# PSUM banks and the order of scores in a two-head causal attention stage

## The diff under test

The transposed groups rotate over three banks, 7, 4 and 5. The value products and the spread sums use bank 6 alone, so the values of a tile wait for the `finish` of the tile before. Tiles 0 to 3 (at most one bank of scores per head) alternate between the two banks of each head, and the scores of tile t run one step earlier; from tile 4 on the order of scores is the old one, and step 3 has no scores. At the start of a pair the scores of tiles 0 and 1 are issued ahead of the value projections, and ScalarE takes the first two exponentials ahead of the copies of the projected values. The transposes of the second head of tile 0 and of the first head of tile 1 (u = 1 and 2) wait for those copies, since banks 4 and 5 hold the projected values until then.

```diff
@@ -611,10 +611,14 @@
             else:
                 eng.wait_ge(evac_d, it * NDV + dve_g.index(g) + 1)
 
-        SB, GB = [0, 2], [4, 5]
+        SB, GB = [0, 2], [7, 4, 5]
         AHEAD = 5
-        YB = [6, 7]
-        BIAS = m.ps[:, YB[1], 0:1]
+        YB = 6
+        BIAS = m.ps[:, YB, 0:1]
+
+        def score_bank(t, h):
+            return SB[h] + (t % 2 if t < 4 else 0)
+
         with nc.Block() as block:
             @block.sync
             def _(sp):
@@ -651,13 +655,15 @@
 
                 def scores(it, t):
                     w = P * (t + 1)
-                    if t:
+                    if t >= 4:
                         pe.wait_ge(shifted, it * U + 2 * t)
+                    elif t >= 2:
+                        pe.wait_ge(shifted, it * U + 2 * t - 2)
                     for a in range(0, w, HALF):
                         b = min(w, a + HALF)
                         for h in range(2):
                             r = slice(h * HD0, (h + 1) * HD0)
-                            ins = nc.tensor.matmul(m.ps[:, SB[h] + a // HALF, 0:b - a],
+                            ins = nc.tensor.matmul(m.ps[:, score_bank(t, h) + a // HALF, 0:b - a],
                                                    m.qT[r, t * P:(t + 1) * P], m.kT[r, a:b], start=True, stop=True)
                     ins.then_inc(scores_done, 1)
 
@@ -665,18 +671,19 @@
                     pe.wait_ge(proj_ready, it * 2 + 2)
                     pe.wait_ge(keys_ready, it * 2 + 2)
                     scores(it, 0)
+                    scores(it, 1)
 
                 def pair_turn(it, more):
                     def turn(u):
                         h = u % 2
                         pe.wait_ge(probs_ready, it * U + u + 1)
-                        if u == 0:
-                            pe.wait_ge(vproj_ready, it * 2 + 2)
+                        if u in (1, 2):
+                            pe.wait_ge(vproj_ready, it * 2 + u)
                         for g in of[u]:
-                            copied(pe, g - 2, it)
+                            copied(pe, g - 3, it)
                             _, k0, k1 = groups[g]
                             for k in range(k0, k1):
-                                ins = nc.tensor.transpose(m.ps[:, GB[g % 2], (k - k0) * P:(k - k0 + 1) * P],
+                                ins = nc.tensor.transpose(m.ps[:, GB[g % 3], (k - k0) * P:(k - k0 + 1) * P],
                                                           m.prob[:, u % 4, k * P:(k + 1) * P], m.ident[:])
                             ins.then_inc(turned_a if g % 2 == 0 else turned_b, 1)
 
@@ -685,25 +692,26 @@
                             for g in of[u]:
                                 copied(pe, g, it)
 
-                        if it or t >= 2:
-                            pe.wait_ge(y_ready, it * NT + t - 1)
-                        elif t == 1:
+                        if it or t >= 1:
+                            pe.wait_ge(y_ready, it * NT + t)
+                        else:
                             pe.wait_ge(bias_ready, 1)
-                        bank = YB[t % 2]
                         for k in range(t + 1):
                             for h in range(2):
                                 r = slice(h * HD0, (h + 1) * HD0)
-                                nc.tensor.matmul(m.ps[r, bank, 0:P], m.v[:, k, r], m.pT[:, h, k, :],
+                                nc.tensor.matmul(m.ps[r, YB, 0:P], m.v[:, k, r], m.pT[:, h, k, :],
                                                  start=(k == 0), stop=(k == t))
 
                         pe.wait_ge(rsum_ready, it * NT + t + 1)
                         for h in range(2):
-                            ins = nc.tensor.matmul(m.ps[h * HD0:(h + 1) * HD0, bank, P:2 * P],
+                            ins = nc.tensor.matmul(m.ps[h * HD0:(h + 1) * HD0, YB, P:2 * P],
                                                    bcast(m.rsum[:, t % 2, h:h + 1], P, HD0), m.ident[:], start=True, stop=True)
                         ins.then_inc(values_done, 1)
 
                     for s in range(1, NT + 2):
-                        if s < NT:
+                        if s < 3:
+                            scores(it, s + 1)
+                        elif 4 <= s < NT:
                             scores(it, s)
                         if s == NT and more:
                             pe.wait_ge(shifted, it * U + U - 1)
@@ -717,9 +725,8 @@
                             turn(2 * s - 2)
                             turn(2 * s - 1)
                     if more:
+                        first_scores(it + 1)
                         values_in()
-                    if more:
-                        first_scores(it + 1)
 
                 project(0, 0)
                 project(0, 1)
@@ -752,7 +759,7 @@
                     dve.wait_ge(keys_ready, 2)
                     dve.wait_ge(scores_done, it * NT + t + 1)
 
-                    nc.vector.tensor_tensor_reduce(m.prob[:, u % 4, 0:w], m.psf[:, SB[h] * HALF:SB[h] * HALF + w],
+                    nc.vector.tensor_tensor_reduce(m.prob[:, u % 4, 0:w], m.psf[:, score_bank(t, h) * HALF:score_bank(t, h) * HALF + w],
                                                    m.pen[:, t, 0:w], 1.0, 3.0e38, ALU.add, ALU.min,
                                                    m.nmax[:, u % 4:u % 4 + 1]).then_inc(shifted, 1)
 
@@ -765,7 +772,7 @@
                                 if u >= 2:
                                     dve.wait_ge(values_done, it * NT + u // 2)
                                 nc.vector.tensor_copy(m.pT[:, u % 2, k0:k1, :].rearrange("p k q -> p (k q)"),
-                                                      m.ps[:, GB[1], 0:(k1 - k0) * P]).then_inc(evac_d, 1)
+                                                      m.ps[:, GB[g % 3], 0:(k1 - k0) * P]).then_inc(evac_d, 1)
 
                     def sums(t):
                         dve.wait_ge(probs_ready, it * U + 2 * t + 2)
@@ -776,7 +783,7 @@
                     def finish(t):
 
                         dve.wait_ge(spread_ready, it * NT + t + 1)
-                        nc.vector.tensor_tensor(m.yT[:, it, t * P:(t + 1) * P], m.ps[:, YB[t % 2], 0:P],
+                        nc.vector.tensor_tensor(m.yT[:, it, t * P:(t + 1) * P], m.ps[:, YB, 0:P],
                                                 m.rsums[:, t % 2, :], ALU.mult).then_inc(y_ready, 1)
 
                     for s in range(1, NT + 2):
@@ -853,11 +860,11 @@
                                 if u >= 2:
                                     act.wait_ge(values_done, it * NT + u // 2)
                                 nc.scalar.activation(m.pT[:, u % 2, k0:k1, :].rearrange("p k q -> p (k q)"),
-                                                     m.ps[:, GB[0], 0:(k1 - k0) * P], ACT.Copy).then_inc(evac_a, 1)
+                                                     m.ps[:, GB[g % 3], 0:(k1 - k0) * P], ACT.Copy).then_inc(evac_a, 1)
 
                     def spread(t):
                         act.wait_ge(values_done, it * NT + t + 1)
-                        nc.scalar.activation(m.rsums[:, t % 2, :], m.ps[:, YB[t % 2], P:2 * P],
+                        nc.scalar.activation(m.rsums[:, t % 2, :], m.ps[:, YB, P:2 * P],
                                              ACT.Copy).then_inc(spread_ready, 1)
 
                     for s in range(1, NT + 2):
@@ -874,11 +881,10 @@
                         if s == NT and more:
                             keys(it + 1)
                     if more:
-
+                        exp(it + 1, 0)
+                        exp(it + 1, 1)
                         act.wait_ge(values_done, it * NT + NT)
                         values_out(it + 1)
-                        exp(it + 1, 0)
-                        exp(it + 1, 1)
 
                 for t in range(TSEL, NT):
                     dropping.act_signs(act, t)
```

## The program it belongs to

```python
q, k, v = split(layernorm(x) @ W_attn.T + b_attn)       # 16 heads of 64
att = q @ k.T / sqrt(64)                                # causal
att = att - FF[:, None]                                 # FF from head 0, same for all heads
att = where(keep[:, None], att, -inf)                   # keep from FF, same for all heads
y = softmax(att) @ v
y = y @ W_proj.T + b_proj
```

## The kernel as it stood

| quantity | value |
|---|---|
| time, median of 3 runs | 890.42 us (886.17 to 900.62) |
| time of the profiled execution | 888.77 us |
| span of its slowest core | 887.0 us |
| TensorE matmul busy, whole span | 696.1 us (78%) |
| VectorE busy, whole span | 519.6 us (59%) |
| ScalarE busy, whole span | 423.0 us (48%) |
| 300 to 360 us, within the attention stage: TensorE matmul / VectorE / ScalarE busy, of 60 us | 53.11 / 28.93 / 31.66 us, granted clock 1.00 |
| 420 to 480 us, the same | 52.68 / 29.45 / 32.46 us, granted clock 1.00 |

### One profiled run, no edit

The page is one execution under the profiler, slowest core; times in us unless marked ns, Lnnn a source line. Parts: engine busy times, 40 slices in busy tenths (PEclk is TensorE's granted clock), DMA queues, the critical chain, the costliest instruction groups (busy, mean ns, idle before and its releaser), DMA issues. The chain is left out here.

```text
span 887.0 us, 15898 instructions; the slowest of 8 cores (871.5 to 887.0 us)
## 1 busy us (share of the span) xinstructions
PE 696.1 (78%) x5744; PEld 448.9 (51%) x5744; DVE 519.6 (59%) x1753; ACT 423.0 (48%) x1001; POOL 88.5 (10%) x80
## 2 busy tenths in 40 slices
PE   4967888846488988889889897758789678757885
PEld 2432222214255656566556565345679547633773
DVE  4538999988965454646464544175872345534552
ACT  1049999974246464645565554042200135433452
POOL 1300000015510000000000000000100042204220
PEclk9967786766889999999999999857755568976885
DMA  3100000000000000000000000020000000021000
GB/s 92 39 25 12 15 22 24 12 1 10 0 1 11 1 10 7 4 11 1 11 1 10 2 1 2 0 78 2 2 4 3 1 28 1 1 78 29 1 1 6
DMA packets 11485, 12.40 MB, mean 14 GB/s; under 512 B 3976, under 2 KB 8848, under 8 KB 11408
## 3 DMA queue, kind: packets, MB, share of 16 engines
q1 hardware_dynamic: 11408, 11.39, 4.7%
HBM read 11.25 MB, written 0.13 MB: 13 GB/s over the span
## 5 line engine op out<-in xcount | busy, mean ns | idle before, releaser
L843 ACT ACTIVATE prob<-prob,nmax 128x256 f32<-128x256 f32 (+7 forms) x128 | 99.0, 773 | 111.9 <-DVE nmax L755 111.8
L755 DVE CUSTOM_DVE_ANT_0 prob<-ps,pen 128x256 f32<-128x256 f32 (+7 forms) x128 | 92.0, 755 | 61.8 <-PE ps L660 61.1
L284 ACT ACTIVATE yT<-pen,cand 128x1024 bf16<-128x1024 f32 (+1 forms) x124 | 114.2, 925 | 0.7
L679 PE MATMUL ps<-ident,prob 128*128 128x128 f32 x576 | 85.8, 286 | 32.2 <-ACT pT L855 32.2
L660 PE MATMUL ps<-kT,qT 64*128 64x512 f32 (+3 forms) x384 | 86.5, 558 | 24.2 <-DVE nmax L755 23.6
L679 PEld LDWEIGHTS ps<-ident,prob 128*128 128x128 f32 x576 | 63.0, 144 | 52.2 <-ACT prob L843 37.1
L696 PEld LDWEIGHTS ps<-pT,v 128*64 128x64 f32 x1152 | 63.2, 139 | 40.8 <-issue 30.3
L696 PE MATMUL ps<-pT,v 128*64 128x128 f32 x1152 | 79.1, 283 | 1.8 <-DVE pT L767 1.8
L767 DVE COPY pT<-ps 128x128 f32<-128x128 f32 (+3 forms) x96 | 46.9, 488 | 51.1 <-PE ps L679 50.5
L310 DVE TENSOR_SCALAR_CACHE_REDUCE yT<-pen,cand 128x640 bf16<-128x640 f32 (+2 forms) x93 | 62.5, 697 | 0.4
L660 PEld LDWEIGHTS ps<-kT,qT 64*128 64x128 f32 x384 | 33.9, 199 | 53.1 <-DVE nmax L755 32.1
(11 more groups left out here) (352 smaller groups left out, 1302.0 us busy)
## 6 DMA issues: line engine op xcount, KB each, us to landing
pack<-in_packs SPq DMA_DIRECT2D x9, 256.0 KB, 2.6
wst<-in_qkv_packs SPq DMA_DIRECT2D x8, 192.0 KB, 2.3
wqkv<-in_wqkv SPq DMA_DIRECT2D x2, 768.0 KB, 6.5
srelu<-in_rope SPq DMA_DIRECT2D x2, 512.0 KB, 4.2
w<-in_w SPq DMA_DIRECT2D x2, 341.0 KB, 3.1
xp<-in_x SPq DMA_DIRECT2D x1, 512.0 KB, 4.1
wprojT<-in_wprojT SPq DMA_DIRECT2D x1, 512.0 KB
wo<-in_wo SPq DMA_DIRECT2D x2, 256.0 KB, 7.3
```

Source lines behind the costliest of these rows:

```text
L284: nc.scalar.activation(m.junk[:, joff(t):joff(t) + P * (t + 1)], m.pen[:, t, 0:P * (t + 1)], ACT.Sign, bias=m.candf[:, i:i + 1], scale=-1. ...
L679: ins = nc.tensor.transpose(m.ps[:, GB[g % 2], (k - k0) * P:(k - k0 + 1) * P], m.prob[:, u % 4, k * P:(k + 1) * P], m.ident[:])
L755: nc.vector.tensor_tensor_reduce(m.prob[:, u % 4, 0:w], m.psf[:, SB[h] * HALF:SB[h] * HALF + w], m.pen[:, t, 0:w], 1.0, 3.0e38, ALU.add, A ...
L843: nc.scalar.activation(m.prob[:, u % 4, 0:w], m.prob[:, u % 4, 0:w], ACT.Exp, bias=m.nmax[:, u % 4:u % 4 + 1], scale=-1.0, accum_out=m.esu ...
```

## Measured

The kernel now needs 3.2% less time.

The changed kernel takes 859.44 us (median of 4 runs, 857.97 to 866.68) against 891.28 us before (median of 4 runs): a ratio of 0.9677, 95% interval 0.9620 to 0.9734, which is 28.8 us less, 24 to 34. The forecast was 873 us with a range of 863 to 884. An execution can fall into a slower state, with a lower clock on the cores of one die (here one of the kernel with two banks did, at 925.21 us), and ratios leave such a run out while medians don't.

What follows compares the result with a forecast made beforehand. TensorE was taken to set the pace of the attention stage. Gains of 13.8 us in the wide steps and 4.6 us at the turns sum to 18.4 us, from 890.4 to 872 us; predicted 873 us, range 863 to 884.

Steps and rivals of the forecast that it cites:

- TensorE as the limit: Attention stage: TensorE sets the pace, working in its own order, so a gap is lost unless a later wait takes it back.
- The third bank: Wide steps, second head's transposes: four move into the gap, 3 x 0.46 + 0.34 = 1.7 us per pair, 13.8 us in all.
- The 32.2 us of idle time: Gaps ahead of the second head's transposes in the wide steps: 32 gaps, 32.2 us in all, over 8 head pairs.
- The last gap: Last wide step of a pair: the gap of 0.34 us ahead of the second head's transposes goes entirely.
- One value bank costs nothing in the wide steps: Attention stage: apart from the new wait in step 3, the single value bank costs nothing elsewhere.
- The turn between pairs: Narrow scores: gaps of 0.72 and 0.62 us close, a new one opens; 0.6 to 0.7 us left, times 7: 4.6 us.
- The new wait: Step 3, value products of tile 1: they wait for VectorE's multiply and the copy behind it, put at 0.7 us.
- The clock: Whole kernel: no term in the sum; a fall named only as a risk of the change, giving about 910 us.
- The strongest way to the other side: Narrow tiles: new waits cost 3 us per turn, 21 us in seven turns, more than both gains, about 893 us.

## Looking back

### Why the prediction was right in its way and too small in its size

The forecast was 873 us, 18.4 us less by its sum; the kernel took 859.4 us, 28.8 us less by the ratio (24 to 34).

**The main cause.** TensorE sets the pace of the attention stage, and the change closes gaps on it. The larger part is the third bank for the transposes, which lets four more of them run while ScalarE still copies the first head's group in the wide steps (tiles 4 to 7): with three banks alone, a pair went from 40.47 to 38.44 us, and with the whole change but two banks it took 39.17 us against 37.15 with the whole. That is 2.03 us per pair, 16.2 us of the 27.7 us that the stage gained (the six pairs in the middle give just that, the first and the last together nearly as much). The early scores and the first scores ahead of the value projections give 1.30 us at each of seven turns between pairs, 9.1 us: from the first instruction of a turn to the scores of tile 4 it was 9.83 us and is 8.53. At the turns the granted clock of the kernel before fell to 0.50 ten times on the 8 cores, behind two gaps of TensorE ahead of the scores of tiles 1 and 2; that cost 2.0 us per core and is gone. Together 27.3 us; at one turn the first of the two gaps was longer by 0.33 us before (1.05 instead of 0.72), and that is gone too. About 1.3 us more came from the code behind the stage, which isn't shown to be the change's doing, as its length differs by as much as 6 us between kernels in which its code is the same.

**TensorE as the limit.** Right from the second pair on: when its gaps closed, a pair became shorter by just that, and no other engine took it back. In the first pair, 70 us long, it isn't the limit throughout: from 200 to 230 us it was busy for 18.9 us and VectorE for 27.1 on the slowest core.

**The third bank: four transposes move into each wide gap, 1.7 us per pair, 13.8 us.** The mechanism was right, down to the remainder (a gap of 0.98 became 0.46 with two transposes behind it). The term was undersized: 16.2 us. By their starts the three wide steps with a gap left gave 0.49 us each instead of 0.46, and the last one 0.52 instead of 0.34. The 32.2 us of idle time that were named are not all of this kind: one gap of 6.61 us in the first pair is among them; the sum didn't use them. The last gap was read as idle time: the record of a transpose is 0.27 us long while they start every 0.115 us, so a gap between transposes that closes gives back some 0.16 us more than the profile's idle time shows.

**One value bank costs nothing in the wide steps.** Right: with the banks changed alone, no wait for it appeared there or among the narrow tiles.

**The turn between pairs: gaps of 0.72 and 0.62 us close, a new one of 0.7 us opens, 0.65 us left per turn, 4.6 us.** The new wait came where it was expected, at 0.56 us. But 1.30 us were left, twice the forecast, 9.1 us in seven turns, and this is the step that was furthest off. By the starts of the instructions, the gap shown as 0.72 us was worth 0.80, and 0.20 more came from running the scores of tiles 0 and 1 back to back (0.85 us together instead of 0.42 and 0.63 apart). The gap shown as 0.62 was worth 0.69. The new wait cost only 0.45 us, not 0.7: it shows as 0.56 idle, and TensorE had already lost time at that place before, where the four transposes of tile 1 had 0.77 us to the next start with a record of 0.66. 1.00 + 0.69 - 0.45 is 1.24, and 0.06 are spread over the rest. The sum should have been made from the starts of the instructions and not from the idle times in brackets.

**The clock.** The forecast gave the clock no term: two windows of 60 us in the stage showed 1.00, and a fall was named only as a risk of the change. It was a loss of the kernel before: one or two falls to 0.50 per core at the turns, 1.3 or 2.8 us each. The page of the profile hides it, since its slices of 22 us show a 9 for 90% or more; the same core's windows of 60 us between and behind those two, 360 to 420 and 480 to 540 us, read 0.97. With the transposes back on two banks there was no fall at any turn, though TensorE idled 2 us more per pair; with three banks but the old narrow gaps there were 18 on the 8 cores. With one narrow gap of 0.62 us left there was none, and none with the value projections ahead of the first scores, where the gaps are 0.29 and 0.56 us. All 28 falls of these two kernels began between 0.3 us before and 0.6 us after the end of the second narrow gap. So in these runs falls came only where both narrow gaps stood, close together; but the gaps alone don't decide, for 84 of the 112 turns that had both passed without a fall. What else decides was not tested.

**The strongest way to the other side, 893 us by new waits among the narrow tiles.** It didn't come; the one new wait is 0.56 us per turn.

### What to carry to other kernels

Measure what a gap costs from the starts of like instructions with and without it, not from the idle time in a profile: on TensorE records overlap, so a gap costs more than it shows, and how much more depends on what stands behind it. With small gaps that is much: between transposes one shown as 0.34 us gave back 0.52; ahead of scores one shown as 0.72 was worth 0.80 and one shown as 0.62 was worth 0.69. Where a group can't be copied out sooner, a further bank still lets the next group run in the wait; it pays by the length of that group (0.5 us here) and not by the length of the gap (0.98 us). The Trainium skill, "Perfetto Trace Analysis", section "Matmuls", has independent groups rotate through PSUM banks for this; the traces here agree, and show the limit: 0.46 us of the gap stayed.

### What the runs showed of the hardware

Gaps far shorter than the time then spent at half clock were enough for a fall: at gaps of 1.05 and 0.62 us TensorE ran some 7 us at 0.50, and on other cores some 3 us. How many falls there are doesn't go by those gaps alone: with the same narrow gaps and the wide ones shortened there were 18 on 8 cores against 10, and why was not tested.

The part behind the stage took 326.1 to 332.1 us, as a mean of 8 cores, in kernels with the same code there. Within the kernel before, the cores differ even more, and there the length goes with the time at half clock: 162 us at 0.50 and 319 us in all on core 5, 246 us and 333 us on core 2. Between the kernels it doesn't, and the cause stays open. So a difference of 5 us between whole kernels doesn't speak of the lines that were changed unless the stage itself shows it.
